# Audio tower: window norms in one go, Wv and Wo folded into one matrix, normalisations on ScalarE, new order of the group part

**Profile.** The page is one execution under the profiler, slowest core; times in us unless marked ns, Lnnn a source line. Parts: engine busy times, 40 slices in busy tenths (PEclk is TensorE's granted clock), DMA queues, the critical chain, the costliest instruction groups (busy, mean ns, idle before and its releaser), DMA issues.

```text
span 1075.3 us, 27350 instructions
## 1 busy us (share of the span) xinstructions
PE 983.5 (91%) x8138; PEld 953.9 (89%) x8138; DVE 877.5 (82%) x1873; ACT 609.2 (57%) x1417; POOL 304.8 (28%) x259
## 2 busy tenths in 40 slices
PE   5897888616999999999999999999999999999994
PEld 4776777516999999999999999999999999999994
DVE  3686676754999989999899988999889998899964
ACT  1121121106777667776677766777677766777642
POOL 3347777560011221112221221111211212212122
PEclk9787787557999999999999999999999999999998
DMA  8777778656100010000010566300010000000000
GB/s 323 273 272 274 261 269 302 238 165 211 52 14 10 10 12 10 12 10 10 10 14 10 185 204 213 100 10 10 10 12 12 10 10 11 11 12 10 7 9 8
DMA packets 57076, 96.96 MB, mean 90 GB/s; under 512 B 9240, under 2 KB 38136, under 8 KB 57048
## 3 DMA queue, kind: packets, MB, share of 16 engines
q1 hardware_dynamic: 42296, 88.20, 24.1%
q0 software_dynamic: 14752, 8.44, 5.8%
HBM read 269.43 MB, written 35.97 MB: 284 GB/s over the span
## 4 chain that ended last, share of the span: by engine, by line
PE 78%; POOL 10%; issue 6%; DVE 4%; DMA 1%; ACT 1%; SPq 0%; POOLq 0%; DVEq 0%
PE bank L895 49%; PE bank L907 24%; POOL routed L549 6%; PE bank L339 1%; DVE xn L604 1%; PE bank L327 1%; POOL y L511 1%; PE bank L325 1%; POOL hb L527 1%; PE bank L884 1%; POOL rstd L534 1%; POOL rstd L518 1%; DVE feat_mid L1297 0%; DMA xs<-x 0%; POOL wnorm L505 0%
## 5 line engine op out<-in xcount | busy, mean ns | idle before, releaser
L895 PE MATMUL bank<-feat_in,wb 128*128 128x128 f32 x4752 | 544.1, 276 | 2.4 <-DVE feat_in L1257 2.4
L895 PEld LDWEIGHTS bank<-feat_in,wb 128*128 128x128 f32 x4752 | 538.6, 193 | 2.7 <-DVE feat_in L1257 2.7
L907 PE MATMUL bank<-wb,feat_mid 128*128 128x128 f32 x2376 | 277.9, 276 | 7.2 <-DVE feat_mid L1303 7.2
L907 PEld LDWEIGHTS bank<-wb,feat_mid 128*128 128x128 f32 x2376 | 272.0, 193 | 7.8 <-DVE feat_mid L1303 7.8
L1093 POOL DMA_INDIRECT out<-ye,tag x66 | 122.9, 1863 | 490.4 <-ACT ye L1021 459.0
L994 ACT ACTIVATE g<-bank 128x256 f32<-128x256 f32 x66 | 25.3, 384 | 233.5 <-PE bank L895 233.5
L1297 DVE SCALAR_TENSOR_TENSOR feat_mid<-u_mid,p_mid 128x256 f32<-128x256 f32 x264 | 94.5, 421 | 2.3
L1101 POOL DMA_DIRECT2D tag<-routed x66 | 37.3, 565 | 180.6 <-DMA out<-ye,tag 168.2
L962 ACT ACTIVATE dist_mid<-u_mid 128x256 f32<-128x256 f32 x264 | 87.4, 404 | 1.4 <-DVE u_mid L1265 1.4
L1283 DVE TENSOR_TENSOR a_mid<-a_mid,m_mid 128x1024 f32<-128x1024 f32 x66 | 80.7, 1223 | 1.0 <-ACT a_mid L1012 1.0
L1291 DVE SCALAR_TENSOR_TENSOR p_mid<-a_mid,z_mid 128x1024 f32<-128x1024 f32 x66 | 80.7, 1222 | 0.1
(11 more groups left out here) (127 smaller groups left out, 1077.7 us busy)
## 6 DMA issues: line engine op xcount, KB each, us to landing
wb<-w_scaled SPq DMA_DIRECT2D x396, 512.0 KB
wst<-wraw SPq DMA_DIRECT2D x48, 576.0 KB, 7.1
wb<-wbase SPq DMA_DIRECT2D x396, 64.0 KB
w_scaled<-wst SPq DMA_DIRECT2D x48, 512.0 KB, 5.6
xr<-routed SPq DMA_DIRECT2D x66, 64.0 KB, 1.8
xs<-x SPq DMA_DIRECT2D x8, 250.0 KB, 5.0
out<-h SPq DMA_DIRECT2D x8, 234.0 KB
tag<-routed POOLq DMA_DIRECT2D x66, 1.0 KB, 2.0
```

What stands on the lines that cost most here:

```text
L895: mm = pe.matmul(hid_ps[p][k // 2][:, k % 2, :], wb[k][:, c, :], feat_in[p][:, c, :], start=(c == 0), stop=(c == KC - 1))
L907: mm = pe.matmul(y_ps[p], feat_mid[p][:, c, f, :], wb[4 + f][:, c, :], start=(f == 0 and c == 0), stop=(f == 1 and c == KC - 1))
```

**Timings so far.**

| what | value |
|---|---|
| time, median of 3 | 1079.22 us (1078.93 to 1084.52) |
| the profiled execution: time, span | 1076.98 us, 1075.3 us |
| TensorE busy, share of the span | 983.5 us, 91% |
| VectorE busy | 877.5 us, 82% |
| ScalarE busy | 609.2 us, 57% |
| GpSimd busy | 304.8 us, 28% |
| granted clock, mean | 0.932 |
| DMA, slices 1 to 9 (26.9 us each) | 323, 273, 272, 274, 261, 269, 302, 238, 165 GB/s |
| DMA, mean over the span | 90 GB/s |

**Task.**

```
def tok(x, kernel, bias):                    # x [32, 125, 64], kernel [9, 64, 128]
    wsq = sliding sum over 9 positions of sum(x * x, axis=-1)
    wnorm = sqrt(max(wsq, 0))
    scale = where(wnorm < 1, 1, 1 / (wnorm + 1e-7))
    v = conv1d(x, kernel, 'VALID') * scale   # [32, 117, 128]
    return relu(tanh(|v| * LAM_HALF) * sign(v) + bias)
def attn(x):                                 # linear attention, state = 0.9 state + 0.1 k v^T
    k, v, q = x @ Wk + bk, x @ Wv + bv, x @ Wq + bq
    mem[t] = sum over s < t of 0.1 * 0.9 ** (t - 1 - s) * (q[t] . k[s]) * v[s]
    return mem @ Wo + bo
h = tok(x, ...)
h = h + attn(layernorm(h))
h = h + moe(layernorm(h))                    # 8 experts, top 2, spline features (KAN), 128 -> 256 -> 128
```

**Patch.** The squares of all of x are taken once at the start, from a second copy of x with positions on the partitions; one matmul with a band matrix gives all window sums, and one power gives all norms. Wv and Wo are multiplied once (and bv with Wo), so that the masked scores times the new v give the attention output directly; the product that gave memT, its copy and the product with Wo become one product. The normalisations xn and x2 move from VectorE (subtract, multiply) to ScalarE (scale and shift, the shift from a small VectorE operation). The bias after tanh and the bias of the output projection are added on GpSimd as before. The orders on all engines are new, the scatter is issued in two halves, PSUM banks are handed out anew, and the loop is written out.

```diff
+        def pe_setup(pe):
+            pe.wait_ge(s["xsq_ready"], 1)
+            pe.matmul(wsq_ps, const("band", L), xsq[:], start=True, stop=True).then_inc(s["window_sums"], 1)
+            pe.matmul(wvo_ps, wa[:, D:2 * D], wa[:, 3 * D:4 * D], start=True, stop=True)
+            pe.matmul(bvo_ps, const("b_v"), wa[:, 3 * D:4 * D], start=True, stop=True).then_inc(s["wvo_done"], 1)
...
-        def pe_mem(pe, g, p):
-            pe.wait_ge(s["am_ready"], g + 1)
-            pe.wait_ge(s["v_ready"], g + 1)
-            for b in range(GB):
-                mm = pe.matmul(memT_ps[:, b * S:(b + 1) * S], v[p][:, b, :], am[p][:, b, :],
...
+        def act_xn(act, g):
+            act.wait_ge(s["shift1_ready"], g + 1)
+            for b in range(GB):
+                a = nc.scalar.activation(xn[p][:, b, :], h[p][:, b, :], ACT.Identity,
+                                         bias=shift1[p][:, b:b + 1], scale=rstd1[p][:, b:b + 1])
...
+        def dve_window_scale(dve):
+            dve.wait_ge(s["x_squared"], 1)
+            nc.vector.tensor_reduce(xsq[:], xt[:].rearrange("p (b c) -> p b c", b=B), AX.X, ALU.add
+                                    ).then_inc(s["xsq_ready"], 1)
+            dve.wait_ge(s["window_sums"], 1)
+            nc.vector.tensor_scalar(wsq[:], wsq_ps, 0.0, None, ALU.max).then_inc(s["wsq_ready"], 1)
+            dve.wait_ge(s["wnorm_ready"], 1)
...
         @block.sync
+            sp.dma_start(xt[:], xtok).then_inc(xt_loaded, 16)
             sp.dma_start(cst[:], consts).then_inc(n_ld, 16)
             sp.dma_start(wc[:], wconv).then_inc(n_ld, 16)
+            sp_group(sp, 0)
...
+            pe_setup(pe)
+            for it in range(NSTEP):
+                pe_conv(pe, it, 0)
+                pe_conv(pe, it, 1)
+                pe_conv(pe, it, 2)
+                pe_xnT(pe, it - 1)
+                pe_conv(pe, it, 3)
+                pe_kq(pe, it - 1)
+                pe_x2T(pe, it - 2)
+                pe_v(pe, it - 1)
+                pe_scores(pe, it - 1)
+                pe_logits(pe, it - 2)
+                pe_o(pe, it - 1)
+                pe_places(pe, it - 2)
...
+            act_squares(act)
+            for it in range(NSTEP):
+                act_xnT(act, it - 1)
+                act_x2(act, it - 2)
+                act_tanh(act, it)
+                act_kq(act, it - 1)
+                act_x2T(act, it - 2)
+                act_e2(act, it - 2)
+                act_x2_again(act, it - 2)
+                act_xn(act, it)
...
-            steps(step, pool)
-            pool_rows(pool, NG - 1, (NG - 1) % 2)
+            pool_wnorm(pool)
+            for it in range(NSTEP):
+                pool_rstd2(pool, it - 2)
+                pool_rows(pool, it - 3, 0, GB)
+                pool_y(pool, it)
+                pool_hb(pool, it)
+                pool_rstd1(pool, it)
+                pool_rows(pool, it - 3, GB, GB * TOPK)
+            pool_rows(pool, NG - 1, 0, GB * TOPK)
...
+            dve_window_scale(dve)
+            dve_wvo(dve)
+            for it in range(NSTEP):
+                dve_weight(dve, it, 0)
+                dve_shift2(dve, it - 2)
+                dve_weight(dve, it, 1)
+                dve_ids(dve, it - 2)
+                dve_weight(dve, it, 2)
+                dve_weight(dve, it, 3)
+                dve_v(dve, it - 1)
+                dve_h(dve, it)
+                dve_am(dve, it - 1)
+                dve_logits(dve, it - 2)
+                dve_stats1(dve, it)
+                dve_max(dve, it - 2)
+                dve_moments1(dve, it)
+                dve_index(dve, it - 2)
+                dve_h2(dve, it - 1)
+                dve_hot(dve, it - 2)
+                dve_stats2(dve, it - 1)
+                dve_shift1(dve, it)
+                dve_gates(dve, it - 2)
+                dve_moments2(dve, it - 1)
+                dve_place(dve, it - 2)
+                dve_rows(dve, it - 2)
+                dve_weight(dve, it, 4)
```

More of the change, by code:

```diff
@@ L71, in constants @@
     put("tile", np.tile(np.arange(NT + 1), (D, 1)))
-    put("half", np.full((D, GB), 0.5))
+    l, w = np.arange(L)[:, None], np.arange(S)[None, :]
+    put("band", ((l >= w) & (l < w + K)).astype(np.float32))
+    put("half", np.full((D, B), 0.5))
     put("minushalf", np.full((D, GB), -0.5))
@@ L130, in audio_tower @@
         xs = [sb(f"xs{p}", [D, GB * L]) for p in range(2)]
[L131 to L138, removed]
+        xt = sb("xt", [L, B * C])
+        xsq = sb("xsq", [L, B])
+        wsq = sb("wsq", [S, B])
+        wnorm = sb("wnorm", [S, B])
+        wnorm_e = sb("wnorm_e", [S, B])
+        winv = sb("winv", [S, B])
+        wscale = sb("wscale", [S, B])
+        wvo = sb("wvo", [D, D])
+        bvo = sb("bvo", [S, D])
         y = [sb(f"y{p}", [S, GB, D]) for p in range(2)]
@@ L145, in audio_tower @@
         rstd1 = [sb(f"rstd1{p}", [S, GB]) for p in range(2)]
+        shift1 = [sb(f"shift1{p}", [S, GB]) for p in range(2)]
         xn = [sb(f"xn{p}", [S, GB, D]) for p in range(2)]
@@ L157, in audio_tower @@
         rstd2 = [sb(f"rstd2{p}", [S, GB]) for p in range(2)]
+        shift2 = [sb(f"shift2{p}", [S, GB]) for p in range(2)]
         rows = [sb(f"rows{p}", [S, GB, TOPK, RW]) for p in range(2)]
@@ L268, in held, with sp_group @@
             eng.wait_ge(n_ld, 16 * NPARAM)
-        def sp_group(sp, g, p):
+        def sp_group(sp, g):
+            if not 0 <= g < NG:
+                return
+            p = g % 2
             if due(g - 1):
                 sp.wait_ge(s["conv_done"], g - 1)
[L278 to L287, removed]
+            sp.dma_start(xs[p][:], x2[:, g * GB * L:(g + 1) * GB * L]).then_inc(x_loaded[p], 16)
@@ L288, in sp_weights @@
+        def sp_weights(sp, it):
+            for n in range(it * WPS, min(it * WPS + WPS, NWB)):
+                q = n % (2 * WPS)
                 sp.wait_ge(s["w_scaled_up"], n + 1)
-                sp.dma_start(w_scaled[bass.ds(n, 1)].rearrange("o p c -> (o p) c"),
-                             wst[q][:, 0:BLK]).then_inc(w_stored[q], 16)
-                if isinstance(n, int) and n + AHEAD >= NWB:
+                sp.dma_start(w_scaled[n], wst[q][:, 0:BLK]).then_inc(w_stored[q], 16)
+                nxt = n + AHEAD
+                if nxt >= NWB:
@@ L316, in dve_weight, with pe_conv @@
                                            ).then_inc(s["w_scaled_up"], 1)
[L319 to L323, removed]
-            for b in range(GB):
[L325 to L331, removed]
+        def pe_setup(pe):
[3 more added lines that the diff above has]
+            pe.matmul(bvo_ps, const("b_v"), wa[:, 3 * D:4 * D], start=True, stop=True).then_inc(s["wvo_done"], 1)
+        def pe_conv(pe, g, b):
+            if not 0 <= g < NG:
+                return
+            p = g % 2
             if b == 0:
@@ L342, in pe_conv, with pe_xnT @@
                 mm.then_inc(s["conv_done"], 1)
[L344 removed]
+        def pe_xnT(pe, g):
+            if not 0 <= g < NG:
+                return
+            p = g % 2
             pe.wait_ge(s["xn_ready"], g + 1)
             if due(g):
[L348 removed]
+                pe.wait_ge(s["xnT_ready"], g)
             for b in range(GB):
@@ L376, in pe_scores, with pe_o @@
             mm.then_inc(s["scores_done"], 1)
-        def pe_mem(pe, g, p):
+        def pe_o(pe, g):
+            if not 0 <= g < NG:
+                return
+            p = g % 2
             pe.wait_ge(s["am_ready"], g + 1)
@@ L382, in pe_mem, with pe_x2T @@
             for b in range(GB):
-                mm = pe.matmul(memT_ps[:, b * S:(b + 1) * S], v[p][:, b, :], am[p][:, b, :],
[L384 to L392, removed]
+                mm = pe.matmul(o_ps[:, b, :], am[p][:, b, :], v[p][:, b, :], start=True, stop=True)
             mm.then_inc(s["o_done"], 1)
-        def pe_x2T(pe, g, p):
+        def pe_x2T(pe, g):
+            if not 0 <= g < NG:
+                return
+            p = g % 2
             pe.wait_ge(s["x2_ready"], g + 1)
             if due(g):
-                pe.wait_ge(s["start_ready"], g)
+                pe.wait_ge(s["x2T_ready"], g)
+            else:
+                pe.wait_ge(s["wvo_ready"], 1)
             for b in range(GB):
@@ L403, in pe_x2T, with pe_logits @@
             mm.then_inc(s["x2T_done"], 1)
-        def pe_logits(pe, g, p):
+        def pe_logits(pe, g):
+            if not 0 <= g < NG:
+                return
+            p = g % 2
             pe.wait_ge(s["x2T_ready"], g + 1)
+            if due(g):
+                pe.wait_ge(s["start_ready"], g)
+            else:
+                pe.wait_ge(s["wsq_ready"], 1)
             for b in range(GB):
@@ L410, in pe_logits, with pe_places @@
             mm.then_inc(s["logits_done"], 1)
-        def pe_places(pe, g, p):
+        def pe_places(pe, g):
+            if not 0 <= g < NG:
+                return
+            p = g % 2
             pe.wait_ge(s["chosen_ready"], g + 1)
@@ L444, in act_xnT, with act_squares, act_tanh @@
-        def act_xnT(act, g, p):
```

(187 more changed lines are left out.)

381 lines of the change are left out of this document (125 added, 256 removed).

**Estimate beforehand.** The prediction took a loop between GpSimd and the other engines to bound the group part, with no engine full. Seven steps gain 28 us, the tail about 5, the start costs about 5: net 28 us, 1051 us, range 1036 to 1066.

**Effect.** Change in run time: -2.8%.

The kernel after takes 1050.74 us (median of 4, 1049.84 to 1053.55), the kernel before 1081.74 us beside it (median of 4, 1078.93 to 1084.52): a ratio of 0.972, 95% interval 0.968 to 0.976. The profiled execution took 1051.31 us, its span is 1049.7 us.

The account below looks back on a forecast made before the run.

Parts of the forecast that it names:

- no engine is full, and the step is a loop through GpSimd: Steady group step: GpSimd busy 17.8 of 25 us, TensorE 23.2; scatters, biases and power on GpSimd alternate with TensorE and VectorE work.
- The steady step of 20.4 us, 4 us less: Steady stretch of the group part: one group of four batches falls from 24.4 us by 4 us to 20.4 us.
- 3.5 us for the passes: TensorE, each step: removing the 16 window-sum matmul passes saves about 3.5 us.
- 1 for xn: Chain of waits, each step: the slow xn, leaving VectorE for ScalarE, counts for 1 us of the 4 us.
- a part of 3 for GpSimd: GpSimd, each step: two pair sums and one power go, 3 us of work, of which only part shortens the step.
- Seven steps at one price, 28 us: Group part: each of seven steps gets 4 us shorter, 28 us together.
- The start, about 5 us for loads and norms: Before the first weight is scaled: a 1 MB load, square, sum and power add about 5 us.
- The tail, 5 us less: From the last y to the first routed tile's load, 55 us: should lose about 5 us.
- The DMA brake, no step under 20 us: Each step moves about 6.4 MB; at the first slice's 323 GB/s this needs 20 us, so no step gets shorter.

**Why the prediction met the time, and which of its steps did not hold.**

**The main cause.** The kernel takes 1050.7 us against 1081.7 beside it (1079.2 in the first measurement) because the seven steps between the first y (the bias after tanh, once per group) and the last take 125.0 us instead of 167.1. In the old loop the per-group norms stood in the way: two sums and a power on GpSimd, 3 us, and sixteen TensorE passes, which in two of the four steady steps fill 3.6 us of the chain of waits, between the transposes of xn and the scatters; in the other two the power stands in the chain, in the last with the two sums. With the norms alone taken out of the old kernel, in its old order and with its loop written out, the seven steps take 146.5 us, half of the way (20.6 of 42.1 us), and the steady step falls from 24.8 to 21.5 us; but the start grew by 16.1 us, so that this kernel took 1072.6 us. The new order and the other parts bring the steady step to 20.0 us. With the sixteen passes alone put back into the new kernel, ahead of the key product, it takes 1077.2 us: nothing is left of the gain. With the same passes near the end of TensorE's step, ahead of the last products only, it takes 1053.2 us. So the norms paid mostly by where they stood, and less by the TensorE time that they used. The clock has a part in this that was not separated: with the passes ahead of the keys TensorE was busy for 88.5 us in the four steady steps, with the same passes at the end for 80.1, and the granted clock of such a step was 0.64 to 0.77 in the first, 0.58 to 0.92 in the second and 0.83 to 0.91 in the kernel after. Of the other half of the step gain, moving the two normalisations back to VectorE cost 7.2 us, taking the attention output in two products again 4.4 us in the median of four runs that spread over 15; the new order was not tried alone.

**That no engine is full, and the step is a loop through GpSimd: held.** After the change GpSimd has 14.9 us of work, 2.3 of issue and 2.7 of waits in a step of 20 us. But the loop also goes through VectorE's queue: with the passes back ahead of the keys, VectorE waited 6.1 us for the product of v, with h behind it, and GpSimd 4.9 us for h. TensorE was then nearly full, 22.4 of 24.7 us.

**The steady step of 20.4 us, 4 us less: held in size.** It is 20.0, against 24.8 in the four steps before (24.4 in the three that the forecast took). The sum was 3.5 us for the passes, 1 for xn, a part of 3 for GpSimd, less new waits, and its terms are not prices that add up. The passes put back ahead of the keys cost 4.4 us per step, not 3.5. The three GpSimd operations put back cost 1.3 us per step for 3.2 us of work, as some waits and scatters became shorter. The 1 us for the normalisations was about right in size, 1.4 us per steady step when they were moved back to VectorE, but not in its mechanism: what costs there, by the trace, is x2, which then stands ahead of v and h and waits some 5 us. The work of x2 was also taken at the price of xn; before, it ran at 342 ns a piece, half of the 720 ns of xn.

**Seven steps at one price, 28 us: this failed.** They gave 42 us, 19.2 in the four steady ones and 23.0 in the first three, which fell from 68.0 to 45.1 us, 7.7 each. In the first two no scatter stands at all. With the norms alone changed the three took 60.5 us, so 15.5 of the 23 us belong to the rest of the change. One part is visible in the order, and it is no gain: the third of them had all eight scatters of the first group ahead of its bias and now has four. The other four, 1.28 us each with their issue, moved behind, and in the end behind the last y: 5.1 us went from the steps to the tail. The rest of the split wasn't tried.

**The start, about 5 us for loads and norms: this failed, by 9 us.** The first y came 14.0 us later. The norms' own chain is short against what it replaced (34.53 − 20.37 = 14.2 us from the last parameter to the first y, before 20.56 − 6.96 = 13.6); all but 0.6 us of the loss is that the last parameter came at 20.4 us instead of 7.0. A load of 1 MB over 125 rows took 15.6 us, 66 GB/s, and held up all that was queued behind it. Padded to 128 rows it was there at 5.8 us, the first y came at 23.7 us, only 3.2 later than before the change, and the kernel took 1042.0 us. The difference is what the Trainium skill would make of it: its page "DMA: Bandwidth & Descriptors", section "Why a DMA increments its semaphore by 16 and not by 1", gives the number of DMA engines as the largest number up to 16 that divides the outer dimension, which is 5 for 125 and 16 for 128; the two runs agree with it, though no view here shows the single DMA engines.

**The tail, 5 us less: this failed.** It is 2.7 us longer, 57.4 instead of 54.7. The new order leaves 28 scatters behind the last y where the old one left 24; the four take 5.1 us, and without them the tail would be some 2.4 us shorter than before (an estimate from these figures). ScalarE also waits 6.2 us there for scatters to land before it can write x2; whether that lengthens the tail was not tried.

**The DMA brake, no step under 20 us: this failed.** It took the 323 GB/s of the first slice as a ceiling; from 50 to 75 us DMA moves 416 GB/s, and one step takes 13.7 us. That the steady step came out at 20 us is no sign of it: GpSimd is occupied there for 17.2 of the 20 us, and the four steps move 318 to 386 GB/s.

That the time was met (1051 against 1050.7) is luck. Three terms missed, by +9 us at the start, +8 in the tail and −14 in the steps, and nearly cancel: 28 us were forecast, and the two traces differ by 25.5. The rest lies in the spread of the kernel before, from 1077.0 us in its profiled execution to 1084.5.

**What to carry to other kernels.**

Ask of every operation in an in-order queue what stands behind it: sixteen passes per step cost 26 us in all ahead of a product on the way to a shared queue, and 2.4 us near its end. Price the first steps of a pipeline apart from the steady ones. Look at the row count of every large load, and try a padded one: three rows of zeros, 128 instead of 125, were worth 8.7 us. A sum that meets the time is no proof of its terms; cut the trace at one event per step and check them one by one, and count what a new order moves across such a cut.

**What the runs showed of the hardware that was not expected.**

- One load over 125 partitions brought all DMA of its stretch down to 230 GB/s, with a busy share of 1.03 shown, against 393 GB/s and 0.99 with 128 partitions.
- A power on GpSimd took 5.46 us for 117x32 and 1.04 us for 117x4.
- Of the 64 scatters of the kernel after, the 34 that do not overlap VectorE's scaling of a 128x1024 weight block take 0.97 to 1.07 us in GpSimd, the 30 that do take 0.98 to 2.04 us. The Trainium skill, page "GPSIMD Engine Reference", section "Specifications", lists GpSimd's SBUF interfaces as shared with VectorE, with contention for instructions with two SBUF inputs; the trace agrees in that the scaling has two and the slow scatters lie beside it, though not every scatter beside it is slow.
- With the norms' load moved behind the parameters, 50 convolution matmuls at the start took 13.4 us, 9 in each 2 us up to the end; in the kernel after, TensorE began as slowly (10 from 26 to 28 us) and then ran 17 from 32 to 34 us. The granted clock reads 1.00 in all these stretches, so it alone doesn't tell TensorE's pace after a long idle time. Why it stayed slow in one and not in the other is open.
